# Moving nine of sixteen gated products per group from VectorE to GpSimd

**Profiler page.** How to read it: one execution, slowest core, us unless ns; L and a number is a source line. 1 busy time by engine, 2 the same in 40 slices (tenths; PEclk the granted TensorE clock), 3 DMA queues, 4 the chain that set the end, 5 groups by cost and what they waited for, 6 DMA issues and landing times.

```text
span 2943.9 us, 53787 instructions
## 1 busy us (share of the span) xinstructions
PE 2343.7 (80%) x16736; PEld 1596.9 (54%) x16736; DVE 2450.5 (83%) x10804; ACT 1359.2 (46%) x2231; POOL 246.0 (8%) x254
## 2 busy tenths in 40 slices
PE   4878877878787248888878888888888988888879
PEld 2333333333332137676666776666666767667667
DVE  4777777777777789999999999998999989989982
ACT  3877778777788231332323413323234133232331
POOL 0000000000000011010010110100101101011010
PEclk9899889898999669889999998898999988989979
DMA  5000000000010000000000000000000000000000
GB/s 154 5 1 4 4 1 4 1 5 4 1 61 1 4 1 1 10 8 2 9 8 2 9 1 9 8 2 9 8 3 9 1 9 8 2 9 3 7 8 4
DMA packets 36412, 29.63 MB, mean 10 GB/s; under 512 B 22256, under 2 KB 35568, under 8 KB 35824
## 3 DMA queue, kind: packets, MB, share of 16 engines
q1 hardware_dynamic: 36080, 25.73, 2.8%
HBM read 21.53 MB, written 4.19 MB: 9 GB/s over the span
## 4 chain that ended last, share of the span: by engine, by line
DVE 41%; PE 33%; issue 12%; ACT 7%; DVEq 5%; DMA 1%; ACTq 0%; SPq 0%; POOL 0%; POOLq 0%
PE pair L1004 8%; PE pair L1016 7%; DVE hot_p L776 5%; PE pair L895 5%; DVE hot_w L780 5%; PE pair L922 3%; DVE sc L668 3%; DVE best_at L672 3%; DVEq L611 3%; DVE chunks L829 3%; PE pair L1050 3%; ACT sign L405 3%; PE pair L991 2%; DVE best L670 2%; DVE best_at L666 2%
## 5 line engine op out<-in xcount | busy, mean ns | idle before, releaser
L1016 PE MATMUL pair<-wup_sb,chunks 128*128 128x256 f32 x2048 | 511.1, 394 | 124.0 <-DVE chunks L829 91.2
L474 ACT ACTIVATE chunks<-pair 128x512 f32<-128x512 f32 x256 | 152.8, 597 | 963.0 <-PE pair L1004 962.8
L1016 PEld LDWEIGHTS pair<-wup_sb,chunks 128*128 128x128 f32 x2048 | 388.4, 194 | 234.1 <-DVE chunks L829 124.8
L922 PE MATMUL pair<-qT,gates 64*128 64x512 f32 (+3 forms) x1536 | 379.6, 604 | 152.8 <-DVE low_now L614 151.2
L1004 PE MATMUL pair<-xnT,wdT 128*128 (+1 forms) x2048 | 488.4, 381 | 0.0
L420 ACT ACTIVATE masked<-masked,low_now 128x768 f32<-128x768 f32 (+7 forms) x512 | 395.5, 772 | 128.3 <-DVE low_now L614 123.9
L614 DVE CUSTOM_DVE_ANT_0 masked<-pair,sign 128x768 f32<-128x768 f32 (+7 forms) x512 | 388.1, 758 | 67.6 <-issue 0.5
L1004 PEld LDWEIGHTS pair<-xnT,wdT 128*128 128x128 f32 x2048 | 386.7, 191 | 68.0 <-issue 19.8
L460 ACT ACTIVATE gates<-pair 128x512 f32<-128x512 f32 x256 | 270.7, 1058 | 266.2 <-PE pair L991 265.9
L991 PE MATMUL pair<-hot_w,hot_p 80*128 80x32 f16 x8192 | 253.2, 181 | 164.7 <-DVE hot_w L780 163.8
L991 PEld LDWEIGHTS pair<-hot_w,hot_p 80*128 80x128 f16 x8192 | 237.5, 100 | 247.0 <-DVE hot_w L780 213.9
(11 more groups left out here) (116 smaller groups left out, 2845.6 us busy)
## 6 DMA issues: line engine op xcount, KB each, us to landing
gates<-in_L_attn_inputs_dram SPq DMA_DIRECT2D x4, 1024.0 KB, 9.5
wup_sb<-in_L_ffn_W_down_dram SPq DMA_DIRECT2D x1, 4096.0 KB, 18.8
wup_sb<-in_L_ffn_W_up_dram SPq DMA_DIRECT2D x1, 4096.0 KB, 12.7
x_in<-in_L_attn_inputs_dram SPq DMA_DIRECT2D x16, 256.0 KB, 2.7
out_dram<-y SPq DMA_DIRECT2D x16, 256.0 KB, 2.2
wvu_sb<-in_L_attn_WV_up_dram SPq DMA_DIRECT2D x1, 1024.0 KB, 18.6
wvd_sb<-in_L_attn_WV_down_dram SPq DMA_DIRECT2D x2, 512.0 KB, 18.5
wqk<-in_L_attn_WQ_dram SPq DMA_DIRECT2D x16, 64.0 KB, 1.9
```

The source lines that it names most:

```text
L922: last = nc.tensor.matmul(pair[k][:, c + at:c + at + m], kT[h * D:(h + 1) * D, odd, i * P:(i + 1) * P], qT[h * D:(h + 1) * D, odd, i * P + ...
L1016: last = nc.tensor.matmul(pair[3][:, j * 512:j * 512 + E], gated[:, s % 2, f % UNIT, j * P:(j + 1) * P], wup_sb[:, f, :], start=(f == 0), ...
```

**Old kernel.**

- time, median of 3 runs: 2944.29 us (2939.49 to 2946.34)
- the profiled execution: 2945.7 us, its span 2943.9 us
- granted TensorE clock, mean: 0.903
- TensorE (PE) busy: 2343.7 us, 80%
- VectorE (DVE) busy: 2450.5 us, 83%
- ScalarE (ACT) busy: 1359.2 us, 46%
- GpSimd (POOL) busy: 246.0 us, 8%
- chain that ended last: DVE 41%, PE 33%, issue 12%, ACT 7%, DVEq 5%, POOL 0%

**Computes.**

```python
xn = layernorm(x)
s = xn + mean_n((diag(softmax(triu(K Q^T / 8))) * (xn @ WV_down[n])) @ WV_up[n])   # 16 heads
q = (xn @ Wq + bq).reshape(B, S, 8, 64)            # 8 query heads, two halves of 32
v1, i1 = top_k(q1 @ K1.T, 10);  v2, i2 = top_k(q2 @ K2.T, 10)
vals, best = top_k(v1[..., :, None] + v2[..., None, :], 10)      # of 100 sums
expert_idx = (i1 * 64 + i2)[best]
h = gelu(x . W_down[expert_idx]) * softmax(vals)
ffn = sum over the picked experts of h * W_up[expert_idx]
out = x + s * silu(ffn)
```

**Patch.** GpSimd makes the products of units 0 to 8 of each group, in a function of its own that runs before its candidate codes for the next group; VectorE keeps units 9 to 15. Each engine has its own semaphore, on which the GELUs and the mixes wait with counts of their own. VectorE's wait for the gates, which stood ahead of its first product, now stands ahead of the step that forms the sums and overwrites `hot_w`.

```diff
--- before.py
+++ after.py
@@ -50,6 +50,7 @@
 SIDE = 2
 UNIT = 2
 UNITS = LOW // UNIT
+POOL_UNITS = 9
 ROWS = GTILES * QH
 HITS = 2 * TOPK
 LOOKUPS = ROWS * TOPK // HITS
@@ -230,6 +231,7 @@
         sc_psum = sem("sc_psum")
         sc_taken = sem("sc_taken")
         pick_begun = sem("pick_begun")
+        sums_begun = sem("sums_begun")
         hit_ready = sem("hit_ready")
         hit_coded = sem("hit_coded")
         top_ready = sem("top_ready")
@@ -245,6 +247,7 @@
         h_psum = sem("h_psum")
         gelu_done = sem("gelu_done")
         gated_ready = sem("gated_ready")
+        gated_by_pool = sem("gated_by_pool")
         mixed = sem("mixed")
         xg_ready = sem("xg_ready")
         v_psum = sem("v_psum")
@@ -355,11 +358,22 @@
                         ALU.mult).then_inc(hit_coded, 1)
 
 
+            def gated_products(g):
+                pool.wait_ge(gates_taken, g * SUBS + SUBS)
+                for s in range(POOL_UNITS):
+                    pool.wait_ge(gelu_done, g * UNITS + s + 1)
+                    if s >= 2:
+                        pool.wait_ge(mixed, g * UNITS + s - 1)
+                    nc.gpsimd.tensor_tensor(gated[:, s % 2, :, :], act_h[:, s % 2, :, :], gates[:, s * UNIT:s * UNIT + UNIT, :],
+                                            ALU.mult).then_inc(gated_by_pool, 1)
+
             candidate_codes(0)
             group_input(0)
             with pool.Fori(0, GROUPS - 1) as g:
+                gated_products(g)
                 candidate_codes(g + 1)
                 group_input(g + 1)
+            gated_products(GROUPS - 1)
 
 
         @block.scalar
@@ -469,8 +483,10 @@
 
             def gelu(g, s):
                 act.wait_ge(h_psum, g * UNITS + s + 1)
-                if s >= 2:
-                    act.wait_ge(gated_ready, g * UNITS + s - 1)
+                if s >= 2 + POOL_UNITS:
+                    act.wait_ge(gated_ready, g * (UNITS - POOL_UNITS) + s - 1 - POOL_UNITS)
+                elif s >= 2:
+                    act.wait_ge(gated_by_pool, g * POOL_UNITS + s - 1)
                 nc.scalar.activation(act_h[:, s % 2, :, :], pair[2][:, s % 2 * 512:s % 2 * 512 + UNIT * GT]
                                      .rearrange("p (k t) -> p k t", t=GT), ACT.Gelu).then_inc(gelu_done, 1)
 
@@ -819,19 +835,19 @@
                     if follows and f == 0:
                         select(g + 1, f)
 
-                    if f == 0:
-                        dve.wait_ge(gates_taken, g * SUBS + SUBS)
-                    if f % UNIT == 0:
+                    if f % UNIT == 0 and f >= POOL_UNITS * UNIT:
                         s = f // UNIT
                         dve.wait_ge(gelu_done, g * UNITS + s + 1)
-                        if s >= 2:
-                            dve.wait_ge(mixed, g * UNITS + s - 1)
+                        dve.wait_ge(mixed, g * UNITS + s - 1)
                         nc.vector.tensor_tensor(gated[:, s % 2, :, :], act_h[:, s % 2, :, :], gates[:, f:f + UNIT, :], ALU.mult
                                                 ).then_inc(gated_ready, 1)
                     if f in SCALE_AT:
                         scale_values(g, SCALE_AT.index(f))
                     if f == NORM_AT:
                         normalised(g)
+                    if f == sums_from:
+                        dve.wait_ge(gates_taken, g * SUBS + SUBS)
+                        dve.sem_inc(sums_begun, 1)
                     if follows and f > 0:
                         select(g + 1, f)
                 if follows:
@@ -1006,7 +1022,10 @@
                 last.then_inc(h_psum, 1)
 
             def mix(g, s, follows):
-                pe.wait_ge(gated_ready, g * UNITS + s + 1)
+                if s < POOL_UNITS:
+                    pe.wait_ge(gated_by_pool, g * POOL_UNITS + s + 1)
+                else:
+                    pe.wait_ge(gated_ready, g * (UNITS - POOL_UNITS) + s + 1 - POOL_UNITS)
                 if s == 0:
                     pe.wait_ge(y_ready, g * GTILES)
                     if follows:
```

**Outcome.** Faster: a run takes 2.7% less time than it did.

| | before | after |
|---|---|---|
| median | 2943.61 us (2939.49 to 2946.34, 4 runs) | 2863.45 us (2859.54 to 2866.52, 4 runs) |
| ratio, 95% interval | | 0.9728 (0.9711 to 0.9745) |
| profiled execution, span | 2945.7, 2943.9 us | 2864.55, 2862.7 us |
| granted TensorE clock, mean | 0.903 | 0.900 |
| VectorE (DVE) busy | 2450.5 us | 2371.5 us |

What follows compares the result with a forecast made beforehand. VectorE and TensorE were taken to share the lead, VectorE holding TensorE up in the first half. Of 6.1 us a group, 5 us kept in 15 groups made 75 us, giving 2869 us, range 2838 to 2912.

Steps and rivals of the forecast that it cites:

- VectorE leads the first half, TensorE waits: First half of a group's expert loop: TensorE waits for VectorE, busy 3.74 of 6 us against VectorE's 5.83.
- The ceiling that the prediction set: Ahead of the mixing matmuls: the gain can't pass TensorE's idle time there, 124.0 us in all, 7.8 us a group.
- Nine products are worth 6.1 us a group, 5 of which are kept: Up to unit 9: nine products of 0.68 us leave VectorE, 6.1 us; 5 us kept in each of 15 groups.
- The second half moves forward whole: From unit 9 on: both engines reach it earlier, and the already tight second half moves forward whole; TensorE full, VectorE 5.83.
- the first mix or the scaling of the attention's values: Expert loop: some of 6.1 us stays lost, as the first mix awaits a slower engine and attention values await VectorE.
- GpSimd's product is hidden: Units 0 to 8: GpSimd's product costs at most 1.70 us, hidden by two buffers behind TensorE's mixing, 2.0 us a unit.
- Contention: VectorE beside GpSimd's products: could spoil the gain; searches expected unhindered, few tensor_tensors affected; one product had taken 1.23 us.
- The way to a slower kernel: Searches held up while GpSimd multiplies: VectorE loses 9 x 1.3 us, gains 6.1, kernel 3028 us; slower had chance 0.09.

**Why the prediction was right, and which terms of it were off.**

The kernel went from 2943.61 to 2863.45 us, ratio 0.9728 (0.9711 to 0.9745); forecast were 2869 us and a range of 2838 to 2912.

Each group of 256 tokens goes through 16 units in its expert loop. The change gives the products of units 0 to 8 to GpSimd; VectorE keeps those of units 9 to 15. The first half of a loop is the time from VectorE's first search to its product of unit 9, the second half the time from there to the one-hot stage.

**The main cause** is VectorE's time. In the first half the searches for the next group's experts lead, and the nine products stood between them. With searches that nobody needs, of about the same length, put in their places and the products still on GpSimd, the first half took 50.10 us, against 51.28 before and 44.38 after the change, and the kernel took 2977.8 us, slower than before. That TensorE no longer waits for a product's place in VectorE's program brought no gain by itself.

The steps:

- **VectorE leads the first half, TensorE waits.** Right. TensorE's idle time ahead of its mixes fell from 124.0 to 45.3 us, VectorE's busy time by 79.0 us, the span by 81.2 us. The ceiling that the prediction set, these 124.0 us, was not passed.
- **Nine products are worth 6.1 us a group, 5 of which are kept.** The net was 5.5 us a group. That this lies so near the forecast is in part luck, as terms that the prediction did not have nearly cancel. The first half fell by 6.9 us, from 51.28 to 44.38: about 5.6 us of products, 0.6 us each on the path instead of 0.68, plus 1.6 us of a wait for the gates and 0.6 us of a wait for the GELU of unit 2 that were left out, less 0.9 us of contention. The 5.6 us are what is left of 51.28 without these two waits, 49.05, above the 43.47 us that the half took, one new wait of 0.21 us aside, with the nine products left out altogether. The second half then gave 1.4 us back.
- **The wait for the gates.** Before, VectorE waited for the last gates ahead of its first product, 30.1 us in all, 24.3 of them in the 15 groups that pick for a following one; once the product was gone it could search instead. With that wait put back alone, the products staying on GpSimd, the kernel took 2896.6 us, 33 us more; 26 of these lay in the first halves.
- **The second half moves forward whole.** This step failed: the half grew from 27.82 to 29.20 us. The reason is on ScalarE: the load of GELU's table (1.28 us) came to stand behind the wait for TensorE. With only the order of the two waits changed, the half took 27.82 us again in all groups but one and the kernel 2840.4 us, 23 us less. It was not, as the prediction had it, the first mix or the scaling of the attention's values that ate part of the gain.
- **GpSimd's product is hidden.** Right: forecast was at most 1.70 us, measured 1.27 us. With the nine products left out altogether the kernel took 2859.7 us, a ratio of 0.9710.
- **Contention.** The expectation that searches are not held up was right. In the trace after the change, from 1000 us on, FIND_INDEX8 on 64 scores took 218 ns on average beside a GpSimd operation and 218 ns without one (line 688), MATCH_REPLACE8 209 and 208, MAX8 209 and 209 (line 686), the second number being without one each time. The tensor_tensors that form the sums did meet GpSimd. In the group shown, five of them take 1.72 us where they take 0.81 us alone. The first of the five is the one held: it took 1.23 instead of 0.33 us, and ended 0.19 us after GpSimd's product (1465.50 + 1.29):

```profile
1465.50 1.29 POOL L367 TENSOR_TENSOR chunks<-chunks,gates 128x512 f32<-128x512 f32 x1 [2.19 <-ACT chunks L490]
1465.75 1.72 DVE L695 TENSOR_TENSOR code<-hot_w 128x160 f32<-128x160 f32 x5
```

The Trainium skill has this as a rule, on its page SBUF — State Buffer, section "SBUF: two separate sides": VectorE and GpSimd share one pair of ports, and a VectorE operation with two inputs in SBUF and a GpSimd operation that reads SBUF exclude each other for a whole instruction, whichever started second being held. By that rule, the traces agree: the sum that started second is held, the searches, which have one input, are not.

- **The way to a slower kernel**, 3028 us if GpSimd's products held up the searches as well, asked the right question, and the answer was no, by the durations above.

**What to carry to other kernels.**

Work can go to a slower engine when its product is off the path (1.27 us against 0.68 us cost nearly nothing here: 3.7 us of the kernel), if the engine that is relieved leads at that place and the helper's work doesn't hold up what it does meanwhile. Look for what else moves with the work: the wait that went with the first product was worth 24 us of VectorE's idle time, and the kernel lost 33 us when it was put back; the new semaphore count cost 23 us, since a wait slid ahead of a table load. After a change of counts, look in the trace whether each table load still passes during a wait; here it did again once the wait that ends last stood nearest to the operation.

**What the runs showed of the hardware.**

- ScalarE's table load took 1.28 us and can be hidden in a wait for another engine, or stand behind it in full. The Trainium skill's page ScalarE: Activation LUTs, section "What ACT_TABLE_LOAD costs", gives 1283 ns for the load, with which the trace agrees, and a drain of about 1380 ns beside it. Here no drain shows: before, the load started 0.02 us after the exponential ended (1512.15 + 0.34, and 1512.51), and after, the GELU started 0.02 us after the load ended (1491.58 + 1.28, and 1492.88).
- Gathering TensorE's idle time in one piece cost more than leaving it in small ones. With searches of the products' length put back on VectorE, TensorE ran ahead and then idled 5.96 us before unit 9; the granted clock was 0.76 in a window of this idleness, and 0.50 over the eight matmuls of the mix behind it, which took 3.78 us instead of 1.99. In each of the 15 groups of that run 5.2 to 6.0 us of idleness ahead of unit 9 was followed by 0.50. With the wait for the gates put back, four groups had 3.7 or 3.8 us of idleness at that place: two were followed by 0.50 and a mix of 3.78 us, two by 1.00. Before the change, in a window in which TensorE was busy 3.74 of 6 us with pieces of 1.42 and 0.94 us of idleness, the granted clock stayed at 1.00. A low clock did not cost everywhere: in the group shown of the changed kernel the first mix came behind 2.40 us of idleness and took 3.52 us, with a granted clock of 0.59 from 1442 to 1444 us, but VectorE led there. With the searches put back the second half was on average 1.9 us longer than in the changed kernel (31.09 and 29.20 us), nearly all of it in that one mix in the group shown. It is one reason why this run was slower than the kernel before at about the same busy time of VectorE (2450.2 and 2450.5 us); the late table load, 1.4 us a group, is the other.
- Extra MAX8 operations on 64 values, five in a row, took up 0.143 us each (96.5 us for 675), though each is shown with a duration of 209 ns: neighbours overlap.
